# Expert 0 in a stage of its own: splitting a mixture-of-experts stage of a one-launch transformer layer

## What was changed

The transposed normed rows that the main loop has anyway are stored too (`n_cols`). A new stage loads them group by group, in the order of the tokens, runs expert 0 on 384 columns at once, adds (1 - p) * common to the residual and writes the table back. The routing is cut in pieces that the engines run between the operations of this stage. The slots then run their own expert alone, with the second layer two slots behind, six row buffers and three output buffers; GpSimd takes the row numbers straight from the lists, without copying them first.

```diff
 # main loop, queue of SyncE and ScalarE
+            def store_cols(group):
+                at_least(sp, t3_ev, 3 * (group.n + 1))
+                sp.dma_start(n_cols[bass.ds(row0, P), :], n_turned).then_inc(st_cols[group.par], 16)
...
+                    at_least(act, st_cols[group.par], 16 * group.shift(-2).j)
                     move_split(nAC, nD, nE, t3_ev)
...
 # the new stage
+        def common_pipeline(eng, step):
+            pipeline(eng, step, -1, C_LOOP0, C_LOOP1, GROUPS + 1)      # C_LOOP0, C_LOOP1 = 18, 28
...
+            def common_step(group):                                    # SyncE
+                nxt, prv = group.shift(1), group.shift(-1)
+                if valid(nxt):
+                    load_cols(nxt)
+                if valid(prv):
+                    store_base(prv)
+                if valid(nxt):
+                    load_c_rows(nxt)
...
+            def common_step(group):                                    # ScalarE
+                    for i in range(GT):
+                        at_least(act, c1_mm, GT * group.n + i + 1)
+                        at_least(act, c_lo_done, GT * group.n + i - 1)
+                        act.activation(c_g32[b][:, :, 0:w], ps[:, 2 * b:2 * b + 2, 0:w], ACT.Gelu, scale=inv_h[:, 0:1]).then_inc(c_gelu, 1)
+                        at_least(act, c2_mm, GT * (group.n - 1))
+                        act.activation(c_hi[group.par][:, 2 * i:2 * i + 2, 0:w], c_g32[b][:, :, 0:w], ACT.Identity, scale=g_scale[:, 0:1]).then_inc(c_hi_done, 1)
...
+                low_half(0)                                            # VectorE
+                low_half(1)
+                add_common(0)
+                add_common(1)
+                low_half(2)
+                route_step(group)
+                add_common(2)
...
+                    for a in range(2):                                 # TensorE, first_layer(i)
+                        c = 2 * i + a
+                        o = ps[:, 2 * c_pair(group, i) + a, 0:w]
+                        for m, (W, n, r) in enumerate(((W1A, P, T[:, 0, 0:w]), (W1A, P, T[:, 1, 0:w]), (W1B, P, T[:, 0, 0:w]),
+                                                       (W1D, P, T[:, 2, 0:w]), (W1E, E_ROWS, E[0:E_ROWS, 0:w]))):
+                            last = nc.tensor.matmul(o, W[0:n, 0, c * P:(c + 1) * P], r, start=m == 0, stop=m == 4)
...
+                    for c in range(FCH):                               # second_layer(k)
+                        nc.tensor.matmul(o, hi, W2hi[:, 0, c, :], start=c == 0, stop=False)
+                        nc.tensor.matmul(o, hi, W2lo[:, 0, c, :], start=False, stop=False)
+                        nc.tensor.matmul(o, lo, W2hi[:, 0, c, :], start=False, stop=False)
...
+                first_layer(0)
+                first_layer(1)
+                second_layer(0)
+                second_layer(1)
+                first_layer(2)
+                if isinstance(group.n, int) and group.n == 2:
+                    count_experts()
+                if isinstance(group.n, int) and 6 <= group.n < 6 + TILES // HOT:
+                    add_tiles(group.n - 6)
+                second_layer(2)
...
 # the slots
-            pipeline(eng, step, -2, SLOT_LOOP0, SLOT_LOOP1, SLOT_TILES + 1, 4)
+            pipeline(eng, step, -3, SLOT_LOOP0, SLOT_LOOP1, SLOT_TILES + 3, SLOTS_AT_ONCE)   # 12, 96; 6 at once
...
-                pool.tensor_copy(ids_in[:, t.r:t.r + 1], row_ids[:, bass.ds(t.n, 1)]).then_inc(f_ids, 1)
+                at_least(pool, mix_done, t.n - SLOTS_AT_ONCE + 1)
                 pool.indirect_dma_start(tok_row[t.r], None, ffn_rows,
...
-                            for i, bank in ((1, 1), (0, 3)):
-                                lhs = W[0:n, 0, c * P:(c + 1) * P] if i else W[0:n, bass.ds(e, 1), c * P:(c + 1) * P]
-                                last = nc.tensor.matmul(o, lhs, r, start=m == 0, stop=m == 4)
+                            last = nc.tensor.matmul(ps[:, b + c // 3, (c % 3) * P:(c % 3 + 1) * P], W[0:n, bass.ds(e, 1), c * P:(c + 1) * P], r,
+                                                    start=m == 0, stop=m == 4)
...
-                    for i in (1, 0):
-                        o = ps[:, 6 + prv.par, (1 - i) * D:(2 - i) * D]
+                if slot_valid(pp):                                     # pp = t.shift(-2)
+                    at_least(pe, mix_done, pp.n - 1)
+                    o = ps[:, 6 + pp.r % 2, 0:D]
```

More of the change, by code:

```diff
@@ L59 @@
 E_ROWS = DK1 + 2
+HOT = 10
+SLOTS_AT_ONCE = 6
 class Group:
@@ L260, in build_kernel @@
         ld_, le_, pr_, eq_, cand = [ar.take(GT * EXPERTS) for _ in range(5)]
-        rt = Area()
+        co = Area()
+        c_cols = [co.take(3 * GT * P // 2).bitcast(f16).rearrange("p (a t) -> p a t", a=3) for _ in range(2)]
+        c_E = [co.take(GT * P // 2).bitcast(f16) for _ in range(2)]
+        c_rows = [k3(co.take(GT * (D + 1)), D + 1) for _ in range(2)]
+        c_g32 = [co.take(2 * GT * P).rearrange("p (a t) -> p a t", a=2) for _ in range(2)]
+        c_hi, c_lo = [[co.take(FCH * GT * P // 2).bitcast(f16).rearrange("p (c t) -> p c t", c=FCH) for _ in range(2)] for _ in range(2)]
+        c_w = [co.take(GT) for _ in range(2)]
+        ex = Area()
+        tok_row = [ex.take(ROW_W) for _ in range(SLOTS_AT_ONCE)]
+        tok_h = [t.bitcast(f16) for t in tok_row]
+        fT = [ex.take(3 * P // 2).bitcast(f16) for _ in range(2)]
+        g32 = [ex.take(D_FF) for _ in range(2)]
+        g_hi, g_lo = [[ex.take(D_FF // 2).bitcast(f16) for _ in range(3)] for _ in range(2)]
+        mixed = [ex.take(D) for _ in range(3)]
+        rt = Area(max(co.at, ex.at))
+        fE = [rt.take(P // 2).bitcast(f16) for _ in range(2)]
         onehot = rt.take(EXPERTS * TILES).rearrange("p (e k) -> p e k", e=EXPERTS)
@@ L275, in build_kernel @@
         slot_q, slot_i = [rt.take(TILES // 2).bitcast(bf16) for _ in range(2)]
-        at_q = rt.take(TILES * P // 2).bitcast(bf16).rearrange("p (k q) -> p k q", q=P)
-        at_i = rt.take(TILES * SLOT_TILES).bitcast(bf16).rearrange("p (k t i) -> p k t i", t=2, i=SLOT_TILES)
         SL = SLOT_TILES
+        at_q = [rt.take(HOT * P // 2).bitcast(bf16).rearrange("p (k q) -> p k q", q=P) for _ in range(2)]
+        at_i = [rt.take(HOT * SL).bitcast(bf16).rearrange("p (k t i) -> p k t i", t=2, i=SL) for _ in range(2)]
         sums, = [rt.take(2 * SL)]
@@ L287, in build_kernel @@
         expert_ids = rt.take(SL).bitcast(i32)
[L289 to L300, removed]
         ps = ctx.enter_context(nc.psum_tensor("ps", [P, 8, 512], f32))
@@ L380, in build_kernel @@
         st_rows = sems("st_rows", 2)
+        st_cols = sems("st_cols", 2)
+        c_ready = sem("c_ready")
+        ld_cols = sems("ld_cols", 2)
+        ld_rows = sems("ld_rows", 2)
+        c1_mm = sem("c1_mm")
+        c_gelu = sem("c_gelu")
+        c_hi_done = sem("c_hi_done")
+        c_lo_done = sem("c_lo_done")
+        c2_mm = sem("c2_mm")
+        c_w_done = sem("c_w_done")
+        base_done = sem("base_done")
+        st_base = sems("st_base", 2)
         rt_g = sem("rt_g")
         rt_v = sem("rt_v")
-        rt_a = sem("rt_a")
         hot_i, hot_q = sem("hot_i"), sem("hot_q")
@@ L474, in split_of, with tiles_of, loop_ended, c_pair @@
             return SPLIT_AT.index(group.n) if isinstance(group.n, int) and group.n in SPLIT_AT else None
+        def common_pipeline(eng, step):
+            pipeline(eng, step, -1, C_LOOP0, C_LOOP1, GROUPS + 1)
+        def tiles_of(group):
+            return 2 if isinstance(group.n, int) and group.n == GROUPS - 1 else GT
+        def loop_ended(eng):
+            for r in range(2):
+                eng.wait_ge(st_rows[r], 16 * (GROUPS // 2))
+                eng.wait_ge(st_cols[r], 16 * (GROUPS // 2))
+        def c_pair(group, i):
+            return (GT * group.par + i) % 2
         def slot_pipeline(eng, step):
-            pipeline(eng, step, -2, SLOT_LOOP0, SLOT_LOOP1, SLOT_TILES + 1, 4)
+            pipeline(eng, step, -3, SLOT_LOOP0, SLOT_LOOP1, SLOT_TILES + 3, SLOTS_AT_ONCE)
+        def out_count(t):
+            return 16 * (2 * t.j + t.r // 3)
         def slot_valid(group):
@@ L554, in store_rows @@
                 sp.dma_start(ffn_rows[bass.ds(row0, GT * P), :].rearrange("(k p) d -> p k d", p=P), rows[group.par]).then_inc(st_rows[group.par], 16)
+            def store_cols(group):
+                row0 = group.n * P
+                if not isinstance(row0, int):
+                    row0 = sp.snap(row0)
+                at_least(sp, t3_ev, 3 * (group.n + 1))
+                sp.dma_start(n_cols[bass.ds(row0, P), :], n_turned).then_inc(st_cols[group.par], 16)
             def step(group):
@@ L559, in step @@
                 if valid(group.shift(-3)):
+                    store_cols(group.shift(-3))
                     store_rows(group.shift(-3))
@@ L588, in _, with load_cols, row_block, load_c_rows @@
             pipeline(sp, step)
-            for r in range(4):
```

(228 more changed lines are left out.)

190 lines of the change are left out of this document (69 added, 121 removed).

## The program it belongs to

```python
xt = layernorm(h).reshape(-1, 192)                  # 16 * 708 = 11328 tokens
route_prob = softmax(xt @ Ws + bs)                  # 9 experts
p, routes = max(route_prob), argmax(route_prob)
out = gelu(xt @ W1[e] + b1[e]) @ W2[e] + b2[e]      # 192 -> 768 -> 192
common, sel = out of expert 0, out of expert routes
final = where(routes == 0, common, p * sel + (1 - p) * common)
return h + final
```

## Where the time went without the edit

| | |
|---|---|
| time, median of 3 runs | 1672.37 us (1669.88 to 1677.16) |
| the profiled execution | 1673.89 us, span 1672.1 us |
| busy in the span: TensorE (PE) | 1381.5 us, 83% |
| VectorE (DVE) | 1058.7 us, 63% |
| ScalarE (ACT) | 845.3 us, 51% |
| GpSimd (POOL) | 705.1 us, 42% |
| from 880 to 940 us: PE, DVE busy | 17.12 and 45.20 of 60 us |
| from 940 to 1660 us: PE, DVE, ACT busy | 684.55, 354.49 and 350.11 of 720 us |

### One profiled run, no edit

The page is one execution under the profiler, slowest core; times in us unless marked ns, Lnnn a source line. Parts: engine busy times, 40 slices in busy tenths (PEclk is TensorE's granted clock), DMA queues, the critical chain, the costliest instruction groups (busy, mean ns, idle before and its releaser), DMA issues.

```text
span 1672.1 us, 46102 instructions
## 1 busy us (share of the span) xinstructions
PE 1381.5 (83%) x14831; PEld 1213.9 (73%) x14832; DVE 1058.7 (63%) x2841; ACT 845.3 (51%) x1480; POOL 705.1 (42%) x993
## 2 busy tenths in 40 slices
PE   4792477889888888888871599999999999999996
PEld 3792256667666666666651289999999999999996
DVE  3564368888888888888875844455545444455543
ACT  1210346666666666666751245544444555554553
POOL 1000144566666666666542523333333333333331
PEclk9896688999999999999975589999999999999998
DMA  9984032321111111111130011111111111111110
GB/s 220 300 213 127 9 95 81 98 77 58 57 57 57 57 57 57 57 57 57 57 96 28 5 37 45 41 39 41 41 42 40 41 40 42 42 40 41 42 43 12
DMA packets 76563, 110.39 MB, mean 66 GB/s; under 512 B 8784, under 2 KB 62493, under 8 KB 76374
## 3 DMA queue, kind: packets, MB, share of 16 engines
q1 hardware_dynamic: 61256, 72.92, 14.8%
q0 software_dynamic: 12304, 34.28, 6.9%
q10 hardware_dynamic: 2944, 2.42, 0.7%
HBM read 80.56 MB, written 36.16 MB: 70 GB/s over the span
## 4 chain that ended last, share of the span: by engine, by line
PE 58%; DVE 12%; ACT 9%; issue 8%; POOL 1%; DMA 0%; DVEq 0%; ACTq 0%; POOLq 0%
PE ps L1564 20%; PE ps L1423 7%; PE ps L1584 6%; PE ps L1586 6%; PE ps L1585 6%; PE ps L1445 5%; PE ps L1573 2%; DVE arena L1091 2%; DVE arena L486 2%; PE ps L1427 1%; DVE arena L1076 1%; ACT arena L804 1%; DVE arena L1075 1%; PE ps L1504 1%; ACT arena L824 1%
## 5 line engine op out<-in xcount | busy, mean ns | idle before, releaser
L1564 PE MATMUL ps<-arena,w_all 128*128 128x128 f16 (+1 forms) x5820 | 348.7, 220 | 3.3 <-ACT arena L904 2.7
L904 ACT ACTIVATE arena<-ps,inv_h 128x768 f32<-128x768 f32 x194 | 172.8, 891 | 346.9 <-PE ps L1564 346.9
L1564 PEld LDWEIGHTS ps<-arena,w_all 128*128 128x128 f16 (+3 forms) x5820 | 337.1, 98 | 7.9 <-issue 5.6
L1584 PE MATMUL ps<-w_all,arena 128*128 128x192 f16 (+1 forms) x1164 | 287.2, 247 | 3.0 <-DVE arena L1347 2.9
L1586 PE MATMUL ps<-w_all,arena 128*128 128x192 f16 (+1 forms) x1164 | 287.3, 247 | 0.0
L1585 PE MATMUL ps<-w_all,arena 128*128 128x192 f16 (+1 forms) x1164 | 287.2, 247 | 0.0
L729 POOL DMA_INDIRECT out_dram<-arena x97 | 102.5, 1057 | 375.7 <-DVE arena L1342 361.3
L1340 DVE SCALAR_TENSOR_TENSOR arena<-ps,arena 128x192 f32<-128x192 f32 x97 | 40.5, 418 | 249.4 <-PE ps L1587 249.4
L1347 DVE SCALAR_TENSOR_TENSOR arena<-arena,g_scale 128x768 f16<-128x768 f32 x194 | 191.6, 1028 | 2.0 <-ACT arena L907 2.0
L907 ACT ACTIVATE arena<-arena,g_scale 128x768 f16<-128x768 f32 x194 | 181.4, 935 | 7.9
L1445 PEld LDWEIGHTS ps<-arena 128*128 128x128 f32 x1080 | 131.5, 195 | 42.9 <-DVE arena L486 23.3
(11 more groups left out here) (264 smaller groups left out, 2988.1 us busy)
## 6 DMA issues: line engine op xcount, KB each, us to landing
ffn_rows<-arena SPq DMA_DIRECT2D x30, 577.5 KB, 3.4
arena<-h_rows SPq DMA_DIRECT2D x60, 288.0 KB, 3.2
arena<-in_L_ffn_W_dram SPq DMA_DIRECT2D x18, 576.0 KB, 6.1
w_all<-in_x_dram SPq DMA_DIRECT2D x16, 588.0 KB
arena<-in_L_ffn_W_dram SPq DMA_DIRECT2D x18, 384.0 KB, 3.6
arena<-in_L_ffn_W_dram SPq DMA_DIRECT2D x36, 192.0 KB, 4.3
h_rows<-in_txt_dram POOLq DMA_DIRECT2D x1, 6144.0 KB, 34.2
h_rows<-w_all SPq DMA_DIRECT2D x16, 147.0 KB
```

Source lines behind the costliest of these rows:

```text
L904: act.activation(g32[i].rearrange("p (b f) -> p b f", b=2), ps[:, bank:bank + 2, 0:384], ACT.Gelu, scale=inv_h[:, 0:1]).then_inc(gelu_done ...
L1564: last = nc.tensor.matmul(o, lhs, r, start=m == 0, stop=m == 4)
L1584: nc.tensor.matmul(o, hi, wc(W2hi), start=c == 0, stop=False)
```

## Timing with the edit

Run time went up by 12.7%.

The kernel takes 1887.35 us (median of 4 runs, 1885.01 to 1888.8) where the kernel before takes 1674.76 (1669.88 to 1678.52): a ratio of 1.1274, 95% interval 1.1242 to 1.1306, so 12.7% slower. The forecast was 1612, 3.6% faster.

The account below looks back on a forecast made before the run. The prediction took TensorE's work to bound the slots: 898 us to the main loop's end + 12 + 290 + 12 + 12 + 13 + 383 = 1620, lowered for overlap to 1612 us, range 1578 to 1648.

Parts of the forecast that it names:

- a slot then needs 1.7 + 0.33 + 1.55, and I keep the fixed 0.4: In the slots: halved first layer, transposes, halved second layer plus loop extra make 3.95 us each, 383 for 97.
- TensorE's work sets the pace: In the slots: ScalarE needs only 1.8 us per slot, so TensorE still bounds the 3.95 us slot.
- The slots with their filling and draining: The stretch after the first gather: 383 us for 97 slots plus 13 for filling and draining.
- 294 as 290: In the new expert 0 stage: 30 groups at 9.8 us each, entered in the sum as 290 us.
- The 0.4: In the slots: the loop's extra over the 6.92 us period of straight code, kept as fixed per slot.
- 13 us: At the slots' start and end: filling and draining them stays at about this time.
- The forecast's rival: Halved slots no longer hide engine handovers or gathers and stay at 4.7 us or more, about 1685 us; slower given 0.06.
- The new stage with its start: Between main loop and slots: 30 groups for expert 0, 290 us, plus about 12 for loading, filling and cold start.
- the routing inside it: In the new stage: routing hides there except for its matmuls and stalls, about 12 us.
- the joint: Between new stage and slots: last group's store and first gather in series, 3.4 us each, with issue about 12.
- the main loop's additional store: In the main loop: storing the extra rows was put at nothing.
- the 8 us taken off for overlap: In the total: some terms overlap, so the sum of 1620 us was lowered to 1612.

## Review

### Why the prediction was wrong

**The main cause.** Taking expert 0 out of the slots halved TensorE's matmuls there but left all address computations of TensorE's instruction queue in place: 37 per slot for the own expert's weights, which are addressed through a register, beside two loads of the expert number. The queue needs 6.8 us on average for them and the 49 matmuls, so the slot went only from 7.3 us to 6.9 (the whole stretch of slots, divided by 97), while the new stage for expert 0, with the routing and the first gather, takes 323 us, about as forecast. With expert 0's weights at fixed addresses in place of the own expert's in both layers, and nothing else changed, the kernel with the change took 1581.73 us in place of 1887.35: 305.6 us in 97 slots, 3.15 us each. That is the distance from the queue's limit down to the next one, TensorE's own work, which was busy for 298 of 300 us then.

**The step that failed** was "a slot then needs 1.7 + 0.33 + 1.55, and I keep the fixed 0.4" and, with it, that TensorE's work sets the pace. It took the engine's busy time for the slot's limit and halved it. Measured: 3.2 us for the first layer's 30 matmuls in place of 1.7, 1.8 for the second layer in place of 1.55, 0.2 to 0.3 for the transposes, and 1.4 to 1.7 of issue ahead of the two layers; 6.8 us against 3.95. The slots with their filling and draining took 668 us where 396 were forecast, 272 of the 275 us by which the forecast was off. The slips in its arithmetic (3.98 written as 3.95, 294 as 290) are 7 us and explain nothing.

**The 0.4 was the warning.** I read the 0.4 us by which the average slot (7.33 us) exceeded a slot of straight code (6.92) as an overhead of the loop. Half of it was the filling and draining of the slots, which are in that average and which the sum counted again with 13 us: ScalarE's first operations of successive slots lie 6.9 us apart in straight code and 7.1 in the loop. The other half was the queue coming to the surface: with fixed addresses the kernel before took 1634.42 us in place of 1671.92, 0.39 us less per slot, and the distance was 6.7 us in straight code and loop alike. So before the change two limits lay close together, TensorE at 6.7 us a slot and its queue at about 7 (an estimate from the 6.8 that it needs after), and the change lowered only the first. The trace of the kernel before shows the 2328 computations of 46 ns in the view of the first layer's line, but neither the page nor the chain lists them, and the forecast did not count them.

**Why the address computations and not the addresses.** With the first layer's weights still addressed through a register, but four addresses per slot in place of 24, the 30 matmuls took 2.03 us and the kernel 1688.8 us. With a fixed address they took 1.88 and the kernel 1672.0. So of the 215 us that a fixed address in the first layer gains, 199 come with 20 computations fewer, though every load still goes through a register.

**The forecast's rival was right in its direction and wrong in its mechanism.** It named a slot of 4.7 us or more, held up by handovers between engines or by gathers. With fixed addresses in both layers the same buffers, gathers and waits ran at 3.45 us a slot. It priced the slower case at 1685; the queue made it 1887. Nor was it TensorE's work: 30 more matmuls per slot at a fixed address, put into the kernel with the change, cost 6 us in all (1893.66), at most some 12.

**What held.** The new stage with its start, the routing inside it and the joint took 323 us where the terms sum to 326; the main loop's additional store cost nothing that shows. With the queue out of the way (fixed addresses) the time was 1582, 30 below the forecast and still in its range: the slots took 358 us in place of 396, because the fixed 0.4 was gone too, while the 8 us taken off for overlap did not show.

**How to see it in a profile.** Between 1240 and 1840 us of the kernel with the change TensorE showed as busy for 475 of 600 us, which looks like an engine near its limit. Its weight loads were busy for 363 of 600, against 295 of 300 with fixed addresses. The Trainium skill, page "Perfetto Trace Analysis", section "Identifying the Most-Contended Engine", says that matmul busy time is not a good measure of how close TensorE is to its roofline, because matmuls are pipelined, and advises to look at the busy share of the weight loads, beside the share of peak work done. The rows here agree: the weight loads' lower share was the truer sign of room, for 30 more matmuls per slot raised it to 434 of 600 us at nearly the same time. The same page's section "Sequencer Loop" says that a sequencer reads one instruction after another, pushes engine instructions into a queue and starts executing control instructions in its own microcode (ucode). The weight loads that come 0.12 us apart with an address computation between them, and 0.01 us apart without, agree with that if the computation is such a control instruction, which the page does not say. It gives no price for one; the 0.12 us are from the trace here.

**What stays open.** The profile records 46 ns for an address computation, yet a weight load behind one comes 0.12 us after the load before it; what fills the rest was not tried. Dividing the gains by the computations taken away (215 us / 97 / 24 = 93 ns, 90 us / 97 / 13 = 72 ns) gives no price for one, because each gain holds more than shorter layers: with fixed addresses in the first layer the 0.6 to 0.9 us of issue ahead of the second layer vanished, and with fixed addresses in the second as well the 0.7 us ahead of the first. In that time the queue loads the expert number. No run left these loads out while the addresses stayed computed, so how the 1.4 us of issue per slot divide between the two is not shown; the loads alone, with all addresses fixed, were hidden.

### What to carry to other kernels

Before halving an engine's work, count what its instruction queue must do per iteration beside it, and ask which of it belongs to the half that stays: a queue hidden under 98 matmuls binds when 49 are left. A register-addressed operand is cheap to use and dear to compute; many offsets from one dynamic index are many computations, and matmuls with the same address share one, even with others between them (four computations for 30 matmuls in the run with four addresses). A recurring "issue" wait of some tenths of a microsecond on a fully busy engine can be a second limit just behind the first.

### What the runs showed of the hardware

- An address computation on TensorE's queue is recorded with 46 ns; where the queue was the limit, a weight load behind one came 0.12 us after the load before it, and one without 0.01 us.
- A value load into a TensorE register took 302 ns (TENSOR_LOAD), and a FUSED_REGOPS behind it 151 (median); both were hidden where all weight addresses were fixed.
- Matmuls without an address computation pass so quickly through the queue that 30 more of them per slot cost 0.06 us, at most some 0.13.
